# A two-layer block with a mixture of experts: the experts' rows are scattered to token order as they are made, and the mixing stage reads them with plain loads

### Which function is being tuned?

```python
top_vals, top_idx = jax.lax.top_k(probs, K)             # K = 2 of E = 8
...
keep = loc < C                                           # C = 1280 rows for each expert
gates = top_vals * keep.astype(top_vals.dtype)
...
buf = jnp.zeros((E, C + 1, h), x.dtype).at[e_flat, l_flat].set(xk)
inp = buf[:, :C]
hid = jnp.einsum('ech,ehf->ecf', inp, W_in)
a, g = jnp.split(hid, 2, axis=-1)
hid = jax.nn.gelu(a, approximate=False) * g
out_e = jnp.einsum('ecf,efh->ech', hid, W_out)
...
gathered = out_pad[e_flat, l_flat].reshape(S, K, h)
y = (gathered * gates[..., None]).sum(axis=1)
```

### What does the change do?

Each row of `buf` grows by two numbers, the token's index in front and its second expert behind, written beside the row on GpSimd before its scatter in attention. In the experts stage VectorE makes each row's target from them (the token, plus 4096 if this expert is the token's second choice), and GpSimd scatters the finished rows of `y` to `expert_out`, which now stands in token order, by two indirect DMAs a tile, placed before the second of its four subtractions of the next tile. ScalarE's plain store goes. Rows that no expert kept are zeros, written in attention by eight plain DMAs, one at the start of each of eight rounds. The loops of SyncE, GpSimd and VectorE in the experts stage are written out instead of looped. In mixing, GpSimd's 64 gathers become plain loads of SyncE, two a step; the load of the bias moves behind them, and TensorE's first turn no longer waits for a load. Some semaphores of layer 1 are shared; its products stay as they were. Cut to its core (the semaphores, buffers and constants that go with it are left out):

```diff
...
-                    pool.dma_start(xrow[n % 2][w][:], d["xn"][t * P:(t + 1) * P]).then_inc(xrow_in[n % 2], 16)
+                    pool.dma_start(xrow[n % 2][w][:, 1:E + 1], d["xn"][t * P:(t + 1) * P]).then_inc(xrow_in[n % 2], 16)
...
             def dispatch(n):
                 pool.wait_ge(xrow_in[n % 2], 32 * (n // 2 + 1))
+                if n == 0:
+                    pool.wait_ge(routing_in, 48)
+                    pool.tensor_copy(token[:, :, 1], expert[:, 1]).then_inc(token_set, 1)
+                    pool.wait_ge(token_set, 2)
+                if n >= 2:
+                    pool.wait_ge(put[n % 2], 16 * 2 * TOPK * (n // 2))
                 for w in range(2):
-                    for c in (2 * n + w, TILES + 2 * n + w):
+                    pool.tensor_copy(xrow[n % 2][w][:, 0:E + 2:E + 1], token[:, 2 * n + w]).then_inc(token_set, 1)
+                for w in range(2):
+                    pool.wait_ge(token_set, 2 * n + w + 3)
+                    for k in range(TOPK):
+                        c = k * TILES + 2 * n + w
                         pool.indirect_dma_start(
                             out=d["buf"], out_offset=bass.IndirectOffsetOnAxis(ap=s["slot_put"][:, c:c + 1], axis=0),
                             in_=xrow[n % 2][w][:], in_offset=None, bounds_check=SLOTS - 1, oob_is_err=False,
...
             blanks = d["buf"].rearrange("(a p r) e -> a p r e", p=P, r=8)
+            no_rows = d["expert_out"].rearrange("(a p r) e -> a p r e", p=P, r=8)
+            NO_ROWS = TOPK * NT // P // 8
+            pool.memset(zeros[:, 0:1], FAR).then_inc(token_set, 1)
+            pool.wait_ge(token_set, 1)
             for n in range(HPAIRS):
                 for p in range(NPC):
                     if n == 0 and p % 4 == 0:
-                        pool.dma_start(blanks[p // 4], zeros.unsqueeze(1).to_broadcast([P, 8, E])).then_inc(buf_blank, 16)
+                        pool.dma_start(blanks[p // 4], zeros.unsqueeze(1).to_broadcast([P, 8, E + 2])).then_inc(buf_blank, 16)
+                    if p == 0 and 6 <= n < 6 + NO_ROWS:
+                        pool.dma_start(no_rows[n - 6],
+                                       zeros[:, 1:E + 1].unsqueeze(1).to_broadcast([P, 8, E])).then_inc(buf_blank, 16)
...
+            pool.wait_ge(buf_blank, 16 * (BLANKS + NO_ROWS))
...
+                wait(sp, target_ready, 2 * (m - 1))
                 sp.dma_start(x[i], one(rows_in, m)).then_inc(x_loaded[i], 16)
...
-            with sp.Fori(0, ROUNDS - 1) as j:
-                round_(j, True)
-            round_(ROUNDS - 1, False)
+            for j in range(ROUNDS):
+                round_(j, j + 1 < ROUNDS)
...
-            with pool.Fori(0, ROUNDS) as j:
-                for i in range(PAIR):
-                    for f in range(FC):
-                        pool.wait_ge(h_high, FC * (PAIR * j + i) + f + 1)
-                        pool.tensor_tensor(hT[i % 2][1][:, f, :], h[i % 2][:, f, :],
-                                           hT[i % 2][0][:, f, :].bitcast(F32), ALU.subtract).then_inc(h_low, 1)
+            def store(m, t):
+                if t == 0:
+                    pool.wait_ge(target_ready, 2 * (m + 1))
+                    pool.wait_ge(y_ready, m + 1)
+                pool.indirect_dma_start(
+                    out=d["expert_out"], out_offset=bass.IndirectOffsetOnAxis(ap=target[m % 8][:, t:t + 1], axis=0),
+                    in_=y[m % 2][:, t, :], in_offset=None, bounds_check=TOPK * NT - 1, oob_is_err=False,
+                ).then_inc(y_stored[m % 2], 16)
+
+            for m in range(PAIR * ROUNDS):
+                for f in range(FC):
+                    if f == STORE_AT and m:
+                        for t in range(RT):
+                            store(m - 1, t)
+                    pool.wait_ge(h_high, FC * m + f + 1)
+                    pool.tensor_tensor(hT[m % 2][1][:, f, :], h[m % 2][:, f, :],
+                                       hT[m % 2][0][:, f, :].bitcast(F32), ALU.subtract).then_inc(h_low, 1)
+            for t in range(RT):
+                store(PAIR * ROUNDS - 1, t)

...
             def keep(m, i):
                 act.wait_ge(y_made, m + 1)
-                wait(act, y_stored[i], 16 * (m // 2))
+                wait(act, y_stored[i], 16 * RT * (m // 2))
                 act.copy(y[i][:], pY[i][:]).then_inc(y_ready, 1)
-
-            def store(m, i):
-                act.wait_ge(y_ready, m + 1)
-                act.dma_start(one(rows_out, m), y[i][:]).then_inc(y_stored[i], 16)
...
-                        if f == 2 and not (first and i == 0):
-                            store(m - 1, 1 - b)
...
-            store(PAIR * ROUNDS - 1, 1)
-            for i in range(2):
-                act.wait_ge(y_stored[i], 16 * (PAIR // 2 * ROUNDS))
...
+
+            def find_target(m, u):
+                dve.wait_ge(x_loaded[u % 2], 16 * (m // 2 + 1))
+                wait(dve, y_stored[u % 2], 16 * RT * (m // 2 - 3))
+                dve.tensor_scalar(second[u][:], x[u % 2][:, :, E + 1], float(m // PER), float(NT), ALU.is_equal,
+                                  ALU.mult).then_inc(target_ready, 1)
+                dve.wait_ge(target_ready, 2 * m + 1)
+                dve.tensor_tensor(target[u][:], second[u][:], x[u % 2][:, :, 0], ALU.add).then_inc(target_ready, 1)
...
+                        if f == 1 and not (last and i == PAIR - 1):
+                            find_target(m + 1, (m + 1) % 8)
...
-            round_(0, True, False)
-            with dve.Fori(1, ROUNDS - 1) as j:
-                round_(j, False, False)
-            round_(ROUNDS - 1, False, True)
+            find_target(0, 0)
+            for j in range(ROUNDS):
+                round_(j, j == 0, j == ROUNDS - 1)
...
             sp.dma_start(w_out[:], d["Wout"].rearrange("(k p) n -> p k n", p=P)).then_inc(consts_in, 16)
-            sp.dma_start(lb_bias[:], d["lb_bias"].rearrange("(o n) -> o n", o=1).to_broadcast([P, NX])).then_inc(consts_in, 16)
...
+            def load_rows(t):
+                wait(sp, sums, SUMS * (t - NR + 1))
+                for k in range(TOPK):
+                    sp.dma_start(ye[k][t % NR][:], ye_rows[k][t]).then_inc(rows_in[t % NR], 16)
+
             for t in range(NR):
                 load(t)
+            for i in range(2):
+                sp.wait_ge(s["y_stored"][i], 16 * SLOTS // P // 2)
+            for t in range(NR):
+                load_rows(t)
+            sp.dma_start(lb_bias[:], d["lb_bias"].rearrange("(o n) -> o n", o=1).to_broadcast([P, NX])).then_inc(raw_in, 16)
             for t in range(STEPS):
                 sp.wait_ge(sums, SUMS * (t + 1))
                 sp.dma_start(x1_rows[t], x1[t % NR][:]).then_inc(x1_out[t % NR], 16)
                 if t + NR < STEPS:
                     load(t + NR)
+                    load_rows(t + NR)
             for u in range(NR):
                 sp.wait_ge(x1_out[u], 16 * ((STEPS - 1 - u) // NR + 1))
-
-        @block.gpsimd
-        def _(pool):
-            for t in range(STEPS):
-                wait(pool, sums, SUMS * (t - NR + 1))
-                for k in range(TOPK):
-                    for w in range(2):
-                        c = k * TILES + 2 * t + w
-                        pool.indirect_dma_start(
-                            out=ye[k][t % NR][:, w, :], out_offset=None, in_=d["expert_out"],
-                            in_offset=bass.IndirectOffsetOnAxis(ap=s["slot_get"][:, c:c + 1], axis=0),
-                        ).then_inc(rows_in[t % NR], 16)
...
-            pe.wait_ge(consts_in, 32)
             turn(0)
+            pe.wait_ge(consts_in, 16)
...
-                    dve.wait_ge(rows_in[r], 64 * (t // NR + 1))
+                    dve.wait_ge(rows_in[r], 16 * TOPK * (t // NR + 1))
...
+                    if t == 0:
+                        dve.wait_ge(raw_in, 16)
                     dve.wait_ge(logits_made, t + 1)
...
-            dve.wait_ge(consts_in, 32)
...
-            ("buf", [SLOTS, E], F32), ("expert_out", [SLOTS, E], F32),
+            ("buf", [SLOTS, E + 2], F32), ("expert_out", [TOPK * NT, E], F32),
...
```

More of the change, by code:

```diff
@@ L41 @@
 SLOTS = NX * CAP
+FAR = float(1 << 20)
 NPAT = 32
@@ L135, in latents @@
         turned_in = [s["raw_out"][:, 2 * u:2 * u + 2].rearrange("p f e -> p (f e)") for u in range(2)]
-        turned_in += [s["first_rows"][:, u].rearrange("p t e -> p (t e)") for u in range(2)]
+        turned_in += [s["first_rows"][:, u].rearrange("p t e -> p (t e)")[:, 0:CH] for u in range(2)]
         by_cos = turned_in[0:2] + [sb("by_cos2", [P, CH])]
@@ L491, in attention @@
         k1 = s["raw_out"][:].rearrange("p f e -> p (f e)").bitcast(BF16)
-        k2 = s["first_rows"][:].rearrange("p i t e -> p (i t e)").bitcast(BF16)
+        k2 = s["first_rows"][:].rearrange("p i t e -> p (i t e)")[:, 0:S // 2].bitcast(BF16)
         q = [s["q0"], q1[0:QKS], sb("q2", [QKS, HP, S], BF16)]
@@ L506, in attention @@
         raw = [sb(f"raw{i}", [P, CH]) for i in range(2)]
```

(64 more changed lines are left out.)

### What did one profiled run look like?

How to read it: one execution, slowest core, us unless ns; L and a number is a source line. 1 busy time by engine, 2 the same in 40 slices (tenths; PEclk the granted TensorE clock), 3 DMA queues, 4 the chain that set the end, 5 groups by cost and what they waited for, 6 DMA issues and landing times. The chain is left out here.

```text
span 2097.6 us, 35073 instructions
## 1 busy us (share of the span) xinstructions
PE 1955.2 (93%) x11874; PEld 1188.8 (57%) x11874; DVE 1532.4 (73%) x3473; ACT 1035.4 (49%) x2246; POOL 516.5 (25%) x932
## 2 busy tenths in 40 slices
PE   7869999999999999999889999997788999999998
PEld 3433333333333333333289999996656777777776
DVE  6879888888888888888145333334878899988883
ACT  3426667777777777777745444443421212222112
POOL 3654123322222222222223333336600000000000
PEclk9989999999999999999989999998899999999998
DMA  6555211111111111110123322215510000000005
GB/s 198 183 172 183 93 33 57 52 35 38 42 41 44 45 44 44 44 44 12 51 77 103 105 90 85 91 46 162 176 41 21 17 4 21 21 21 21 11 11 165
DMA packets 111780, 143.69 MB, mean 69 GB/s; under 512 B 12152, under 2 KB 96768, under 8 KB 111232
## 3 DMA queue, kind: packets, MB, share of 16 engines
q1 hardware_dynamic: 87248, 98.09, 14.7%
q0 software_dynamic: 10400, 31.47, 4.5%
q10 hardware_dynamic: 13968, 12.06, 1.7%
HBM read 85.10 MB, written 56.10 MB: 67 GB/s over the span
## 5 line engine op out<-in xcount | busy, mean ns | idle before, releaser
L854 ACT ACTIVATE at_wt<-at_B 128x512 f32<-128x512 f32 (+3 forms) x1280 | 606.7, 538 | 241.6 <-PE at_B L953 235.5
L1259 DVE TENSOR_REDUCE at_piece_max<-at_A 128x1 f32<-128x512 f32 x768 | 487.2, 682 | 54.7 <-PE at_A L934 52.7
L971 PE MATMUL at_O<-at_wt,at_v 128*32 128x512 f32 (+3 forms) x2560 | 314.0, 543 | 0.0
L754 POOL TENSOR_SCALAR_AFFINE_SELECT at_wt<-at_wt 128x128 f32<-128x128 f32 x512 | 148.1, 295 | 615.3 <-ACT at_wt L854 606.7
L1256 DVE CUSTOM_DVE_ANT_0 at_junk<-at_A,s_hide 128x128 bf16<-128x128 f32 (+3 forms) x512 | 230.1, 486 | 68.1 <-PE at_A L934 67.6
L1474 PE MATMUL ex_H<-ex_xT,ex_w_in 128*128 128x256 f32 x1920 | 248.5, 286 | 4.0 <-DVE ex_xT L1581 4.0
L1474 PEld LDWEIGHTS ex_H<-ex_xT,ex_w_in 128*128 128x128 f32 x1920 | 237.7, 193 | 4.4 <-DVE ex_w_out L1586 4.4
L1595 DVE TENSOR_TENSOR ex_h<-ex_act_a,ex_H 128x256 f32<-128x256 f32 x160 | 66.8, 418 | 213.3 <-ACT ex_act_a L1523 213.2
L2170 ACT ACTIVATE l_act_g<-l_G 128x512 f32<-128x512 f32 x80 | 48.0, 600 | 305.7 <-PE l_G L2084 241.3
L1516 POOL TENSOR_TENSOR ex_hT<-ex_h,ex_hT 128x256 fp32r<-128x256 f32 x160 | 123.8, 778 | 254.3 <-ACT ex_hT L1527 254.3
L934 PE MATMUL at_A<-s_k,s_q 96*128 96x512 bf16 (+2 forms) x480 | 164.7, 360 | 21.2 <-PEq L104 9.6
(11 more groups left out here) (275 smaller groups left out, 2789.8 us busy)
## 6 DMA issues: line engine op xcount, KB each, us to landing
buf<-at_room POOLq DMA_DIRECT2D x10, 1024.0 KB, 8.8
s_first_rows<-buf SPq DMA_DIRECT2D x40, 256.0 KB, 2.7
expert_out<-ex_y ACTq DMA_DIRECT2D x40, 256.0 KB, 2.2
s_raw_in<-in_W_in SPq DMA_DIRECT2D x8, 1024.0 KB, 5.1
q_parts<-parts SPq DMA_DIRECT2D x16, 384.0 KB, 3.5
s_down<-in_x SPq DMA_DIRECT2D x8, 512.0 KB, 4.5
xn<-s_raw_in SPq DMA_DIRECT2D x8, 512.0 KB, 5.3
at_v<-v SPq DMA_DIRECT2D x16, 256.0 KB, 3.0
```

The source lines that it names most:

```text
L754: pool.affine_select(block_, block_, [[1, P]], ALU.is_ge, 0.0, base=0, channel_multiplier=-1).then_inc(hidden, 1)
L854: act.activation(wt[(HP * p + h) % NE_][:, q0:CH], pB_of(p, h, u)[:, q0:CH], ACT.Exp, scale=D ** -0.5).then_inc(wt_ready, 1)
L971: pe.matmul(pO[j % 2][rows, q0:CH], vs[n % 3][:, kt // TPC, kt % TPC, :], wt[(HP * p + h) % NE_][:, q0:CH], start=kt < 2 and not late, sto ...
L1259: ins = dve.tensor_reduce(top, pA[slot % NA][:, 0:w], AX.X, ALU.max)
```

### How long did it take before?

| what | value |
|---|---|
| time, median of 3 runs | 2097.68 us (2095.53 to 2097.81) |
| profiled execution: its time, its span | 2099.31 us, 2097.6 us |
| busy in the whole span: PE, DVE, ACT, POOL | 93%, 73%, 49%, 25% |
| experts, 1060 to 1425 us: PE, DVE, ACT, POOL busy | 362.74, 137.61, 175.08, 123.78 us of 365 |
| passage to mixing, 1425 to 1440 us: the same | 6.44, 1.16, 1.76, 8.27 us of 15 |
| mixing, 1440 to 1520 us: the same | 63.62, 67.86, 38.15, 53.94 us of 80 |

### Did it help?

The edit cost 1.0% of the run time.

The changed kernel takes 2118.87 us (median of 7 runs, 2114.74 to 2122.64) against 2097.43 us of the kernel before on the same chip (8 runs): ratio 1.0102, 95% interval 1.009 to 1.0114. It is slower by 1%, where 2092.5 us and "faster" were forecast.

A forecast was written before the change was run, and what follows sets the result against it. TensorE was taken to set the pace in the experts stage, VectorE in mixing. Terms of -3 - 3 + 0.5 + 0.5 = -5 us gave 2092.5 us, range 2086 to 2099.

The forecast's parts named there:

- the scatters should cost nothing inside the stage: Experts stage: two scatters per tile fit GpSimd's 3.58 us gap; fourth subtraction ends near 1214.4, before TensorE's 1214.92; no cost.
- this danger: Experts stage: scatters of 1.4 us make the fourth subtraction 0.3 us late in 40 tiles, 12 us; chance of slower 0.08.
- after its last tile they replace a store of about the same length: End of experts stage: scatters take the store's place; the subtractions before them may end up to 0.5 us later.
- the copies and zero writes added in attention: 0 to 1 us: Attention: the added copies and zero writes fall on a GpSimd with long idle stretches, costing 0 to 1 us.
- 3.1 us, forecast 3: Mixing: plain loads end VectorE's 2.6 us of waits for gathered rows in five places, worth 3 us with knock-on.
- the knock-on: Mixing: unspecified further gain from ending VectorE's 2.6 us of waits for gathered rows, included in the 3 us.
- 2.1 us, forecast 3: Start of mixing: TensorE's first turn free of the bias, only Wout waited for; VectorE starts 3 us earlier.
- the 6 us forecast: Mixing: 3 us from VectorE's earlier start and 3 us from plain loads in place of gathers.

### Why was the prediction wrong?

**The main cause: two scatters in the wrong place of GpSimd's queue close a loop that paces the experts' tiles.** The change is slower by 1% (2118.87 against 2097.43 us) because GpSimd must scatter the last tile's rows before it may make three of the four low parts that the next output products need, and those products make the next rows. With nothing moved but the two scatters, to behind the fourth subtraction, the kernel took 2099.51 us, 19.4 us less, of which its trace places 16.8 us in these tiles, and TensorE's wait for GpSimd fell from 10.2 us in 25 waits to the one of 2.3 us at the stage's end.

**The step that failed first: "the scatters should cost nothing inside the stage".** The prediction put the scatters into a gap of 3.58 us and ended them, with the three subtractions behind them, at 1214.4 us, 0.5 us ahead of TensorE. (Its terms alone put the scatters' end at 1211.9 us; the 1212.2 it states has 0.3 us to spare.) Three things were wrong in it.

- The start. It let the scatter start when y was copied; the trace shows it 0.83 us later. With the scatters moved to where y had long been ready, the first one started 0.15 us behind the subtraction ahead of it, so the 0.83 us goes with the wait for y.
- The price. It took 0.97 us for each, from the gathers of mixing. Where VectorE cuts the next expert's weights into high and low parts at the same time (two operations from 1344.07 us, 1.29 us in all), the second scatter took 1.36 to 1.49 us, in 21 tiles, and in each of them it ended 0.24 to 0.25 us behind VectorE's second operation. The Trainium skill, "SBUF — State Buffer", section "SBUF: two separate sides", says that GpSimd is locked out of the SBUF ports that it shares with VectorE while VectorE runs an operation in a 2-port mode, and then cannot write the descriptors of its DMAs. The fixed distance from the end of VectorE's operation agrees with that; which mode the operation ran in, no row shows. With the scatters moved, away from the cutting of the weights, all 40 second scatters took 0.97 to 0.98 us. There five of the first ones took 1.22 to 1.27, beside VectorE's scaling of the attention rows, which like the cutting reads both inputs from SBUF; beside operations with one input from PSUM they stayed at 1.00.
- The form. It compared one tile's end with the time at which TensorE wanted it in the old trace. But what comes late delays the next y, and the next scatters start from that. The right test was the sum around the ring: 0.59 us copy, 0.83 until the first scatter, 2.68 for both (with the 0.31 between), 2.14 for three subtractions, 0.06, and 3.17 to the next copy, together 9.47 us, against the 9.07 us that TensorE needs for a tile. Of the tiles with the price of 0.97, fourteen just fit (9.07 to 9.19 us) and three early ones took 10.0 (9.3 before); the 21 beside the cutting of weights took about 9.59, which is 11.2 us of the loss. Over the stage that is 14.6 us, and 2.3 more in the last tile, where TensorE waited 3.01 us and its output products then took 4.63 us instead of 3.14: 0.6 us behind the end of that wait the granted clock fell from full (2.4 GHz) to half (1.2 GHz) for 3.4 us. In the run with the plain store it fell in the same way behind a wait of 2.25 us; in the kernel before, behind the same 2.25 us, it fell only when the output products were over. So that part is not owed to the change alone.

The prediction had named this danger, dearer scatters that make TensorE late in each tile, with 2104 us; it was the case that came, at 16.9 us instead of 12, though by the scatters' late start and one dear scatter in 21 of the tiles, and not by two dear ones in all 40. It was given too small a chance.

**The second step: "after its last tile they replace a store of about the same length".** The scatter is about as long as the store, but the barrier waits for GpSimd's drain, the instruction that ends its part of the stage, and with indirect DMAs just issued that took 8.58 us (0.78 before). Mixing's first load was issued 9.94 us behind the last copy of y instead of 2.66, which is 7.3 us. With the scatters replaced by a plain store of ScalarE, which leaves the rows in slot order so that mixing adds rows of other tokens, and all else kept, the drain was 0.91 us, the load came 2.66 us behind the copy, and the kernel took 2095.41 us. The old trace had shown such a drain: it took 15.97 us at the end of mixing, 5.3 of them after the last gather was prepared; there it lay beside other work.

**The third step: "the copies and zero writes added in attention: 0 to 1 us".** It counted GpSimd's time, which is indeed idle, and not the DMA engines'. With two words more in a row of `buf`, the packets of the ten DMAs that fill it with zeros in attention's first round (the blanking) went from 4096 bytes and 160 ns to 4128 bytes and 236 ns; the engines were busy 0.82 instead of 0.50 of the stretch, loads of attention came late, and its first round took 57.10 us instead of 49.78. With the same ten DMAs spread over two rounds the round took 49.78 us again and the kernel 2111.43 us, 7.4 us less. With the burst left as it is, the round took 57.10, 56.08 and 53.54 us in three kernels, so its cost lies between 3.8 and 7.3 us. The Trainium skill, "DMA: Bandwidth & Descriptors", section "SWDGE vs HWDGE vs iDMA", gives a packet as 4096 bytes at most by preference; it has no price for more, and no run here shows that the size by itself costs: packets of the same 4128 bytes took 196 ns in the spread blanking and 175 ns in the later scatters into `buf`. Why the crowded burst stretches them, while it left the packets of 4096 bytes at 160 ns, stays open; the size, the row pitch of 1032 bytes and the meeting with attention's loads were not told apart.

**What was right.** Mixing gains nearly what was said. From VectorE's first step to its 16th it is 69.97 us instead of 73.12 (3.1 us, forecast 3): 2.1 us of waits for gathered rows within these steps have gone, and the knock-on, which the prediction did not name, is VectorE's small step on the variance, which took 261 ns on average beside GpSimd's gathers and takes 169 now, 1.4 us in fifteen steps. From the barrier to its first step it is 8.16 us instead of 10.25 (2.1 us, forecast 3; the wait for the bias has gone, and TensorE waits 2.9 us for Wout); in the traces of the three experiments, with the same mixing, it was 6.51, 8.83 and 6.37 us, so this part is not settled to better than 1 us. Together that is 5.2 of the 6 us forecast, against 31.5 us of new cost in the tiles (16.9), the barrier (7.3) and the blanking (7.3). Not foreseen is a gain of 4.6 us at the barrier ahead of the experts stage, where GpSimd's drain took 3.17 us instead of 7.78; what shortens it was not tried and stays open.

### What carries over to other kernels?

When work is put into an engine's gap, go around the whole ring that it closes (here y, scatter, subtraction, output, y) and compare the sum with the period of the engine that sets the pace; a gap that is wide enough in one tile is no proof. Put work that nobody in the stage waits for behind what the others wait for. Moving indirect DMAs into a stage that ends in a barrier also moves their drain in front of that barrier, and a row that is a few bytes longer is to be priced by the time of its packets on the DMA engines, in the traffic that they meet, and not by its bytes.

### What did the runs show of the hardware?

- GpSimd's drain at a block's end took 8.56 to 8.58 us right behind two scatters, in the three kernels with them there, 6.6 us beyond the preparation of the last one although in the changed kernel the last two scatters landed 2.1 to 2.2 us after their start; it took 0.78 and 0.91 us where the block had issued none.
- In the blanking of 2560 packets, a packet of 4128 bytes took a median of 236 ns where one of 4096 took 160; with the blanking spread over two rounds it took 196, and in the later scatters into `buf` 175.
- VectorE's small target addition took 0.58 us beside a subtraction of GpSimd (1066.61 us) and 0.16 us where GpSimd was idle (1059.51 us), the counterpart of the scatter's 1.38 against 0.97 us. In mixing before the change, five of its variance steps took 0.41 to 0.42 us instead of 0.17, and each ended 3 to 8 ns behind the end of GpSimd's preparation of a gather.
